# A two-layer graph block on one core: layer-norm statistics of x moved to ScalarE, the inverse deviation moved behind the first product, raw first-layer passes moved out of the edge counting

## The chip, the core and the metric

The kernel runs on one core of a Trainium2 chip. The core has five engines with their own instruction queues: PE (TensorE, matrix products), DVE (VectorE), ACT (ScalarE), POOL (GpSimd) and SP (SyncE, which here only issues DMAs). They meet only through semaphores. The metric is the device time of one execution in microseconds, smaller is better.

## The reference

`x` is 256 nodes by 512 features, and `src`, `dst` are 4352 edges (17 per partition and side, 34 tiles of 128). Cut to what matters:

```python
def _layernorm(x, axis=-1, eps=1e-05):
    m = jnp.mean(x, axis=axis, keepdims=True)
    v = jnp.var(x, axis=axis, keepdims=True)
    return (x - m) / jnp.sqrt(v + eps)

# layer 0, on h = max(_layernorm(x), 0)
h = h @ W + b
adj = zeros(256, 256); adj[row, col] = 1; adj[col, row] = 1; adj = adj + eye
adj = adj / max(adj.sum(axis=1), 1)
out = dw[0]*h; cur = h
for i in range(3): cur = adj @ cur; out = out + dw[i+1]*cur
x = x + relu(out)
# layer 1, on h = max(_layernorm(x), 0): a graph convolution of width 2048 with relu, one back to 512,
# each with W1, b1 or W2, b2, then every group of 64 features is divided by its norm
x = x + layer1(h)
```

## The kernel before

Nodes are two tiles of 128 (`t` = 0, 1). What follows is in the order in which the work depends on itself; every engine's program is written out by hand, and an engine runs its instructions strictly in that order, so a wait holds back everything behind it on the same engine.

**Counting.** DVE turns the edges into one-hot rows (`onehot(g)`, line 515, ten instructions, seven of four edge tiles and three of two), POOL having made the index row. PE multiplies source and destination one-hots of each edge tile `q` into `ps_count` (line 754, two matmuls per tile, 68 in all), which gives the matrix of edge counts. Twelve filler matmuls (`keep_warm`, line 741) run on PE ahead of it.

**Statistics of x.** DVE makes `bn_stats`, `bn_aggr` and `var_eps` of each tile (lines 526 to 530) behind its third one-hot instruction. POOL makes `rstd = var_eps ** -0.5` and `shift = -mean * rstd` (lines 305, 307). ACT makes `work = Relu(rstd * x + shift)` (line 370, semaphore `h0_done`).

**First layer.** PE transposes `work` (line 763) behind edge tiles 11 and 15, ACT copies the result to `h0t` (line 374), and PE multiplies it with the raw fp32 weights: four passes per node tile, one for each block of 128 features, into `ps_q[t]`, which ACT has seeded with the bias (line 365). The passes of tile 0 stand behind edge tiles 19, 23, 27 and 31; those of tile 1 stand in the chain that follows (`q_part`).

```python
    if q in (11, 15):
        t = (q - 11) // 4
        pe.wait_ge(h0_done, t + 1)
...
    if q in (19, 23, 27, 31):
        q_part(0, (q - 19) // 4, (q - 15) // 4)
...
q_part(1, 0, 2)
```

**The chain after counting.** ACT and DVE copy the counts to `count_b` (lines 379, 535). PE adds the transpose (`ps_tr`, lines 778, 782). DVE makes `s_adj` and its row sums (line 539), the reciprocal `r_inv`, and `r_w3`, `r_hi`, `r_lo` (lines 543 to 551). The polynomial in the adjacency matrix takes two rounds of products (`times_poly`, line 798). `b_hi`, `b_lo` are the high and low halves of the polynomial, `node_hi`, `node_lo` (`q_hi` on ACT, line 383; `q_lo` on DVE, line 562) those of the first layer's output. Their products into `ps_bq` (line 717, twelve matmuls of 512 columns, called the `bq` products below) give `out`. PE waits for `deg_done` ahead of them, because the degrees (`ps_deg`) lie in the same banks. Each of the two `q_hi`, `q_lo` steps needs all four passes of its tile.

**After the chain.** PE spreads `dinv` (line 828), DVE scales the count matrix with it (line 588), ACT splits it (`m_hi`, line 430), DVE takes the rest (`m_lo`, line 592), and then forms the sum `x + relu(out)` (line 596) and its statistics. The aggregation products, and then the two wide products of layer 1, keep PE busy to the end. ACT splits the weights of layer 1 on the side (`split_hi(u, c)`, line 357, each one 128x512), POOL makes the low halves (`split_lo`, line 313), SP loads the units into four buffers (`raw`). The one-hots lie in the last two of these, so units 2 and 3 are loaded only when the counting has ended; unit 4 waits until both tiles of the first layer are done (`q_ps_done`).

Of the kernel before, what the change touches and what calls it, by code (L numbers as in the profile page):

```python
# [51 lines left out]
def gnn_block(nc, x, src, dst, w, b, dw, w1, b1, w2, b2, out):  # L52
# [19 lines left out]
    WARM_START = 12  # L72
# [9 lines left out]
    with ExitStack() as ctx:  # L82
        def sb(name, shape, dt=F32):
            return ctx.enter_context(nc.sbuf_tensor(name, shape, dt))

        def sem(name):
# [46 lines left out]
        stats = sb("stats", [P, NT, 6])  # L133
        mean_var = sb("mean_var", [P, NT, 2])
# [3 lines left out]
        shift = sb("shift", [P, NT])  # L138
# [7 lines left out]
        r_w3 = sb("r_w3", [P, NT])  # L146
# [19 lines left out]
        ps_deg = [ps[0][:, 0:2], ps[1][:, 0:2]]  # L166
# [47 lines left out]
        eye_done, var_done, shift_done, onehot_done, r_w_done, s_done, r_done = (  # L214
            sem(n) for n in ("eye_done", "var_done", "shift_done", "onehot_done", "r_w_done", "s_done", "r_done"))
# [73 lines left out]
        def _(pool):  # L289
# [6 lines left out]
            nc.gpsimd.memset(dinv[:], 1.0).then_inc(consts_done, 1)  # L296

            pool.wait_ge(consts_done, 3)
# [50 lines left out]
        def _(act):  # L349
# [58 lines left out]
            q_hi(0)  # L408
            for t in range(NT):
                act.wait_ge(b_ps_done, t + 1)  # L410
                nc.scalar.activation(b_hi[:, t, :], ps_b[t][:, 0:N], ACT.Copy).then_inc(b_hi_done, 1)
            q_hi(1)
            for t in range(NT):
                act.wait_ge(deg_ps_done, t + 1)
                nc.scalar.activation(deg[:, t:t + 1], ps_deg[t][:, 0:1], ACT.Copy).then_inc(deg_done, 1)
# [66 lines left out]
        def _(dve):  # L482
# [38 lines left out]
            onehot(0)  # L521
            onehot(1)
            onehot(2)
            for t in range(NT):
                dve.wait_ge(x_in[t], 16)
                n_stats = mine(nc.vector.bn_stats(stats[:, t, :], x_sb[:, t, :]))
                dve.wait_ge(dve_own, n_stats)
                n_aggr = mine(nc.vector.bn_aggr(mean_var[:, t, :], stats[:, t, :]))
                dve.wait_ge(dve_own, n_aggr)
                nc.vector.tensor_scalar(var_eps[:, t:t + 1], mean_var[:, t, 1:2], EPS, None,  # L530
                                        ALU.add).then_inc(var_done, 1)
            for g in range(3, len(GROUPS)):
                onehot(g)
            dve.wait_ge(counted, ET)
# [12 lines left out]
            nc.vector.tensor_scalar(r_w3[:], r_inv[:], dw_sb[:, 3:4], None, ALU.mult).then_inc(r_w_done, 1)  # L547
            dve.wait_ge(r_w_done, 1)
            nc.vector.tensor_copy(r_hi[:], r_w3[:]).then_inc(r_hi_done, 1)
            dve.wait_ge(r_hi_done, 1)  # L550
            n_lo = mine(nc.vector.tensor_tensor(r_lo[:], r_w3[:], r_hi[:].bitcast(F32), ALU.subtract))
            nc.vector.tensor_scalar(poly_hi[:, 1, :], s_adj[:, 1, :].bitcast(F32), r_hi[:, 1:2].bitcast(F32), None,
                                    ALU.mult).then_inc(poly_hi_done[1], 1)
            dve.wait_ge(dve_own, n_lo)
            for t in range(NT):
                nc.vector.tensor_scalar(poly_lo[:, t, :], s_adj[:, t, :].bitcast(F32), r_lo[:, t:t + 1], None,  # L556
                                        ALU.mult).then_inc(poly_lo_done, 1)
            nc.vector.tensor_scalar(r_w0[:], row_sum[:], dw_sb[:, 0:1], None, ALU.mult).then_inc(r_w0_done, 1)

            def q_lo(t):  # L560
                dve.wait_ge(q_hi_done, t + 1)
                nc.vector.tensor_tensor(node_lo[:, t, :], ps_q[t][:], node_hi[:, t, :].bitcast(F32),
                                        ALU.subtract).then_inc(q_lo_done, 1)
# [16 lines left out]
            q_lo(0)  # L580
            for t in range(NT):
                dve.wait_ge(b_hi_done, t + 1)
                nc.vector.tensor_tensor(b_lo[:, t, :], ps_b[t][:, 0:N], b_hi[:, t, :].bitcast(F32),
                                        ALU.subtract).then_inc(b_lo_done, 1)
            q_lo(1)
# [127 lines left out]
        def _(pe):  # L713
# [37 lines left out]
            for q in range(ET):  # L751
# [6 lines left out]
                if q in (11, 15):  # L758
                    t = (q - 11) // 4
# [7 lines left out]
                if q in (19, 23, 27, 31):  # L767
                    q_part(0, (q - 19) // 4, (q - 15) // 4)
# [182 lines left out]
```

## Time and profile before

| what | value |
|---|---|
| time, median of 3 runs | 101.36 us (100.47 to 104.87) |
| time of the profiled execution | 100.7 us |
| its span, first to last instruction | 98.5 us |
| mean granted TensorE clock | 0.968 |
| PE busy | 84.1 us (85%) |
| DVE busy | 42.9 us (44%) |
| ACT busy | 48.9 us (50%) |
| POOL busy | 49.1 us (50%) |

Busy time is an average over stages with different limits: until about 43 us the engines hand work to one another, and from there to 88.8 us PE works without a pause. The 2.2 us between the time and the span lie outside the first and the last instruction.

### The profile page before, as it was taken

How to read it: one execution, taken by the hardware profiler on the slowest of the kernel's cores; microseconds unless marked ns; L12 is line 12 of the kernel's file. 1: busy time of each engine (PE TensorE's matmuls, PEld its weight loads, DVE VectorE, ACT ScalarE, POOL GpSimd, SP SyncE). 2: the span in 40 equal slices, each digit the busy share in tenths (PEclk: the TensorE clock that was granted, in tenths of full speed). 3: DMA queues.
4: the chain of work that ended last, by engine and by line, in shares of the span. 5: the costliest groups of instructions: out<-in, count | busy, mean ns of one | idle time of the engine just before them, and what ended most of it. 6: DMA issues, size and time to landing. Idle time of an engine off the chain costs nothing.

```text
span 98.5 us, 1561 instructions
## 1 busy us (share of the span) xinstructions
PE 84.1 (85%) x555; PEld 71.0 (72%) x555; DVE 42.9 (44%) x103; ACT 48.9 (50%) x106; POOL 49.1 (50%) x53
## 2 busy tenths in 40 slices
PE   5995579988989979999999999999999999998000
PEld 4673365742658656989999999999999999997000
DVE  5899990029871399850320111111011111126980
ACT  3207086016769842779986667773322233345300
POOL 5008800000999502999999999999940000000050
PEclk9999999999999996699999999999999999999985
DMA  2699600008947950019391920000000000000014
GB/s 37 139 366 411 233 0 7 0 7 276 385 187 243 408 205 0 0 40 366 57 366 58 330 77 0 0 0 0 0 0 7 0 0 0 0 0 0 0 53 160
DMA packets 6232, 10.88 MB, mean 110 GB/s; under 512 B 705, under 2 KB 1233, under 8 KB 6226
## 3 DMA queue, kind: packets, MB, share of 16 engines
q1 hardware_dynamic: 5938, 10.78, 31.6%
q8 instruction: 4, 0.07, 0.3%
q10 hardware_dynamic: 288, 0.02, 0.2%
q14 instruction: 2, 0.02, 0.0%
HBM read 10.27 MB, written 0.52 MB: 110 GB/s over the span
## 4 chain that ended last, share of the span: by engine, by line
PE 69%; DVE 15%; ACT 4%; POOL 4%; issue 2%; DMA 2%; DVEq 0%; ACTq 0%; POOLq 0%
PE bank L717 59%; PE bank L754 4%; DVE raw L515 4%; PE bank L798 2%; POOL shift L307 2%; POOL rstd L305 2%; DMA edge_i<-in_src 2%; PE bank L923 2%; DVE temp L695 1%; ACT work L370 1%; DVE s_adj L539 1%; DVE bank L588 1%; DVE stats L600 1%; ACT node_hi L441 1%; DVE poly_lo L592 1%
## 5 line engine op out<-in xcount | busy, mean ns | idle before, releaser
L313 POOL TENSOR_TENSOR wt_lo<-raw,wt_hi 128x512 fp32r<-128x512 f32 x32 | 40.2, 1316 | 12.5 <-DVE poly_lo L556 12.5
L643 DVE TENSOR_TENSOR z_lo<-bank,z_hi 128x256 fp32r<-128x256 f32 x16 | 6.8, 424 | 34.9 <-ACT z_hi L462 34.9
L357 ACT ACTIVATE wt_hi<-raw 128x512 fp32r<-128x512 f32 x32 | 18.2, 627 | 0.0
L717 PE MATMUL bank<-feat_hi,wt_hi 128*128 128x256 f32 x64 | 16.1, 284 | 0.2 <-ACT feat_hi L447 0.2
L717 PE MATMUL bank<-feat_hi,wt_lo 128*128 128x256 f32 x64 | 16.0, 283 | 0.0
L456 ACT ACTIVATE bank<-bank,bias 128x256 f32<-128x256 f32 x16 | 7.2, 447 | 17.1 <-PE bank L717 17.1
L717 PE MATMUL bank<-wt_hi,z_lo 128*128 128x256 f32 (+1 forms) x48 | 15.4, 320 | 0.0
L717 PE MATMUL bank<-wt_hi,z_hi 128*128 128x256 f32 (+1 forms) x48 | 15.3, 319 | 0.0
L717 PE MATMUL bank<-wt_lo,z_hi 128*128 128x256 f32 (+1 forms) x48 | 15.2, 318 | 0.0
L717 PEld LDWEIGHTS bank<-feat_hi,wt_hi 128*128 128x128 f32 x64 | 12.2, 191 | 0.4 <-issue 0.4
L717 PEld LDWEIGHTS bank<-feat_hi,wt_lo 128*128 128x128 f32 x64 | 12.3, 192 | 0.0
L345 POOL TENSOR_TENSOR work<-temp,x_sb 128x256 f32<-128x256 f32 x2 | 1.4, 722 | 20.9 <-DVE temp L695 20.9
L717 PE MATMUL bank<-feat_lo,wt_hi 128*128 128x256 f32 x64 | 10.1, 283 | 0.0
L515 DVE TENSOR_TENSOR raw<-edge_b,column 128x2048 bf16<-128x2048 bf16 (+1 forms) x10 | 9.9, 1057 | 0.1
L754 PEld LDWEIGHTS bank<-raw 128*128 128x128 bf16 x68 | 7.2, 106 | 3.7 <-issue 2.3
L754 PE MATMUL bank<-raw 128*128 128x256 bf16 x68 | 9.7, 295 | 0.0
L717 PEld LDWEIGHTS bank<-wt_hi,z_hi 128*128 128x128 f32 x48 | 9.1, 190 | 0.8
L717 PEld LDWEIGHTS bank<-wt_hi,z_lo 128*128 128x128 f32 x48 | 9.1, 189 | 0.6
L717 PEld LDWEIGHTS bank<-wt_lo,z_hi 128*128 128x128 f32 x48 | 9.0, 188 | 0.7
L717 PEld LDWEIGHTS bank<-feat_lo,wt_hi 128*128 128x128 f32 x64 | 8.8, 192 | 0.0
L717 PE MATMUL bank<-raw,temp 128*128 128x512 f32 x16 | 8.1, 596 | 0.0
L462 ACT ACTIVATE z_hi<-bank 128x256 fp32r<-128x256 f32 x16 | 6.1, 384 | 1.3
(123 smaller groups left out, 107.4 us busy)
## 6 DMA issues: line engine op xcount, KB each, us to landing
raw<-in_L_gnn_W SPq DMA_DIRECT2D x9, 1024.0 KB, 6.2
x_sb<-in_x SPq DMA_DIRECT2D x2, 256.0 KB, 3.9
out<-work SPq DMA_DIRECT2D x4, 128.0 KB, 1.8
z_sb<-in_L_gnn_b SPq DMA_DIRECT2D x1, 256.0 KB, 5.3
edge_i<-in_dst ACTq DMA_DIRECT2D x1, 17.0 KB, 1.7
edge_i<-in_src SPq DMA_DIRECT2D x1, 17.0 KB, 2.0
dw_sb<-_L_gnn_diffusion_weights ACTq DMA_DIRECT2D x1, 2.0 KB, 3.7
bias_rows<-in_L_gnn_b SPq DMA_DIRECT2D x1, 8.0 KB, 7.1
```

The source lines that it names most:

```text
L305: nc.gpsimd.tensor_tensor(rstd[:, at], var_eps[:, at], minus_half[:, at], ALU.pow).then_inc(rstd_done, 1)
L307: nc.gpsimd.tensor_scalar(shift[:, at], mean_var[:, t, 0:1], rstd[:, at], -1.0, ALU.mult, ALU.mult).then_inc(shift_done, 1)
L313: nc.gpsimd.tensor_tensor(wt_lo[:, slot[u], c, :], raw[:, u % RAW, c, :], wt_hi[:, slot[u], c, :].bitcast(F32), ALU.subtract).then_inc(lo_ ...
L357: nc.scalar.activation(wt_hi[:, slot[u], c, :], raw[:, u % RAW, c, :], ACT.Copy).then_inc(hi_done[u], 1)
L456: nc.scalar.activation(ps_z[j % ZR][:, 0:N], ps_z[j % ZR][:, 0:N], ACT.Relu, bias=bias1[:, j:j + 1]).then_inc(z_relu_done, 1)
L462: nc.scalar.activation(z_hi[:, j % ZR, :], ps_z[j % ZR][:, 0:N], ACT.Copy).then_inc(z_hi_done, 1)
L515: nc.vector.tensor_tensor(onehots[:, q % ONEHOTS:q % ONEHOTS + n].rearrange("p t s (v d) -> p (t s) v d", d=2), edge_b[:, q:q + n].rearran ...
L643: nc.vector.tensor_tensor(z_lo[:, j % ZR, :], ps_z[j % ZR][:, 0:N], z_hi[:, j % ZR, :].bitcast(F32), ALU.subtract).then_inc(z_lo_done, 1)
L717: last = nc.tensor.matmul(bank, stationary, moving, start=start and i == 0, stop=stop and i == len(terms) - 1, skip_group_check=skip_group ...
L754: last = nc.tensor.matmul(ps_count[s][:, 0:N], onehots[:, q % ONEHOTS, 0, s * P:(s + 1) * P], onehots[:, q % ONEHOTS, 1, :], start=q == 0, ...
L798: last = nc.tensor.matmul(banks[m][:, 0:N], s_adj[:, c, at], part[:, c, :], start=False, stop=c == NT - 1 and part is poly_lo, skip_group_ ...
L923: last = nc.tensor.matmul(ps_out[k][:, t * HALF:(t + 1) * HALF], m_t[:, s, t * P:(t + 1) * P], (node_hi, node_lo)[low][:, s, halves[k]], s ...
```

## The change

Statistics: DVE no longer touches x in the counting. ACT sums each tile with an accumulating Copy, turns the sum into `minus_mean`, makes `work = Relu(x - mean)` without the inverse deviation, and sums the squares of `x - mean` with an accumulating Square that writes into `ps_q`. From these it makes `var_eps`; POOL takes the power of both tiles at once. The deviation `std` (reciprocal of `rstd`, on DVE) scales the bias that is seeded into `ps_q`, and `rstd` is applied where the product is split (`q_hi`, `q_lo`). Order: the transposes stand behind edge tiles 15 and 19; no raw pass stands in the counting; tile 0's four passes take the places that tile 1's had and one more, and tile 1's four stand behind the degree products. The degrees lie in bank 3, so PE no longer waits for `deg_done`. The last `bq` products are grouped by output tile. There are 14 filler matmuls at the start instead of 12. `r_w3` is folded into `r_hi` and `r_lo`.

```diff
-    WARM_START = 12
+    WARM_START = 14
...
-        ps_deg = [ps[0][:, 0:2], ps[1][:, 0:2]]
+        ps_deg = [ps[3][:, 2 * t:2 * t + 2] for t in range(NT)]
...
-            for t in range(NT):
-                at = slice(t, t + 1)
-                pool.wait_ge(var_done, t + 1)
-                nc.gpsimd.tensor_tensor(rstd[:, at], var_eps[:, at], minus_half[:, at], ALU.pow).then_inc(rstd_done, 1)
-                pool.wait_ge(rstd_done, t + 1)
-                nc.gpsimd.tensor_scalar(shift[:, at], mean_var[:, t, 0:1], rstd[:, at], -1.0, ALU.mult,
-                                        ALU.mult).then_inc(shift_done, 1)
+            pool.wait_ge(var_done, 1)
+            nc.gpsimd.tensor_tensor(rstd[:], var_eps[:], minus_half[:], ALU.pow).then_inc(rstd_done, 1)
...
-            act.wait_ge(bias0_in, 16)
+            for t in range(NT):
+                act.wait_ge(x_in[t], 16)
+                nc.scalar.activation(work[:, t, :], x_sb[:, t, :], ACT.Copy,
+                                     accum_out=x_total[:, t:t + 1]).then_inc(x_total_done, 1)
+                act.wait_ge(x_total_done, t + 1)
+                nc.scalar.activation(minus_mean[:, t:t + 1], x_total[:, t:t + 1], ACT.Copy,
+                                     scale=-1.0 / D).then_inc(minus_mean_done, 1)
+                act.wait_ge(minus_mean_done, t + 1)
+                nc.scalar.activation(work[:, t, :], x_sb[:, t, :], ACT.Relu,
+                                     bias=minus_mean[:, t:t + 1]).then_inc(h0_done, 1)
             act.wait_ge(q_written, 1)
             for t in range(NT):
-                nc.scalar.activation(ps_q[t][:], bias0, ACT.Copy).then_inc(q_seeded, 1)
-
-            for t in range(NT):
-                act.wait_ge(rstd_done, t + 1)
-                act.wait_ge(shift_done, t + 1)
-                nc.scalar.activation(work[:, t, :], x_sb[:, t, :], ACT.Relu, bias=shift[:, t:t + 1],
-                                     scale=rstd[:, t:t + 1]).then_inc(h0_done, 1)
+                nc.scalar.activation(ps_q[t][:], x_sb[:, t, :], ACT.Square, bias=minus_mean[:, t:t + 1],
+                                     accum_out=square_total[:, t:t + 1]).then_inc(x_squared, 1)
+            act.wait_ge(x_squared, NT)
+            act.wait_ge(consts_done, 4)
+            nc.scalar.activation(var_eps[:], square_total[:], ACT.Identity, bias=eps[:],
+                                 scale=1.0 / D).then_inc(var_done, 1)
...
-            for c in range(DT):
+            for c in range(DT - 1):
                 split_hi(1, c)
             act.wait_ge(counted, ET)
             nc.scalar.activation(count_b[:, 0, :], ps_count[0][:, 0:N], ACT.Copy).then_inc(count_done[0], 1)
+            act.wait_ge(bias0_in, 16)
+            act.wait_ge(std_done, 1)
+            for t in range(NT):
+                nc.scalar.activation(ps_q[t][:], bias0, ACT.Copy, scale=std[:, t:t + 1]).then_inc(q_seeded, 1)
             def q_hi(t):
                 act.wait_ge(q_ps_done, t + 1)
-                nc.scalar.activation(node_hi[:, t, :], ps_q[t][:], ACT.Copy).then_inc(q_hi_done, 1)
+                nc.scalar.activation(node_hi[:, t, :], ps_q[t][:], ACT.Copy,
+                                     scale=rstd[:, t:t + 1]).then_inc(q_hi_done, 1)
...
-            onehot(0)
-            onehot(1)
-            onehot(2)
-            for t in range(NT):
-                dve.wait_ge(x_in[t], 16)
-                n_stats = mine(nc.vector.bn_stats(stats[:, t, :], x_sb[:, t, :]))
...
-            for g in range(3, len(GROUPS)):
+            for g in range(len(GROUPS)):
                 onehot(g)
+            dve.wait_ge(rstd_done, 1)
+            nc.vector.reciprocal(std[:], rstd[:]).then_inc(std_done, 1)
...
-                if q in (11, 15):
-                    t = (q - 11) // 4
+                if q in (15, 19):
+                    t = (q - 15) // 4
                     pe.wait_ge(h0_done, t + 1)
...
-                if q in (19, 23, 27, 31):
-                    q_part(0, (q - 19) // 4, (q - 15) // 4)
...
-            q_part(1, 0, 2)
+            q_part(0, 0, 2)
...
             times_poly(ps_srs, 0, [(srs_seeded[m], 1) for m in range(NT)], srs_ps_done)
-            q_part(1, 2, 3)
+            q_part(0, 2, 3)
             times_poly(ps_b, 1, [(base_done, m + 1) for m in range(NT)], b_ps_done)
-            q_part(1, 3, LAST)
+            q_part(0, 3, LAST)
...
-            pe.wait_ge(deg_done, NT)
...
+            q_part(1, 0, LAST)
```

PE in the counting, from the first edge tiles on, before (`raw` holds the one-hots, `eye,work` are the transposes, `raw,temp` a raw pass, since `h0t` lies in `temp`):

```order
L754 MATMUL bank<-raw 128x256 x24
L763 MATMUL bank<-eye,work 128x128 x4
L754 MATMUL bank<-raw 128x256 x8
L763 MATMUL bank<-eye,work 128x128 x4
L754 MATMUL bank<-raw 128x256 x8
L717 MATMUL bank<-raw,temp 128x512
L754 MATMUL bank<-raw 128x256 x8
```

and now, with the fillers ahead and behind (`ones_r`):

```order
L749 MATMUL bank<-ones_r 128x256 x14
L762 MATMUL bank<-raw 128x256 x32
L771 MATMUL bank<-eye,work 128x128 x4
L762 MATMUL bank<-raw 128x256 x8
L771 MATMUL bank<-eye,work 128x128 x4
L762 MATMUL bank<-raw 128x256 x20
L778 MATMUL bank<-ones_r 128x256 x2
L762 MATMUL bank<-raw 128x256 x8
```

The four raw passes, one behind every eight count matmuls, have left the counting, and the two groups of transposes stand eight count matmuls later.

PE around the `bq` products before (`ones_r,m_t` are the degrees):

```order
L717 MATMUL bank<-raw,temp 128x512
L717 MATMUL bank<-ones_r,m_t 128x2 x4
L717 MATMUL bank<-node_hi,b_hi 128x512 x2
L717 MATMUL bank<-node_hi,b_lo 128x512 x2
L717 MATMUL bank<-node_lo,b_hi 128x512 x2
L717 MATMUL bank<-node_hi,b_hi 128x512 x2
```

and now:

```order
L725 MATMUL bank<-raw,temp 128x512
L725 MATMUL bank<-ones_r,m_t 128x2 x4
L725 MATMUL bank<-raw,temp 128x512 x4
L725 MATMUL bank<-node_hi,b_hi 128x512 x2
L725 MATMUL bank<-node_hi,b_lo 128x512 x2
L725 MATMUL bank<-node_lo,b_hi 128x512 x2
L725 MATMUL bank<-node_hi,b_hi 128x512
L725 MATMUL bank<-node_hi,b_lo 128x512
L725 MATMUL bank<-node_lo,b_hi 128x512
```

Four raw passes of tile 1 have come in between the degrees and the products.

ACT from the second polynomial round to `m_hi` (`poly_hi<-bank` of 128x512) before:

```order
L383 ACTIVATE node_hi<-bank 128x512
L411 ACTIVATE b_hi<-bank 128x256 x2
L383 ACTIVATE node_hi<-bank 128x512
L415 ACTIVATE deg<-bank 128x1 x2
L357 ACTIVATE wt_hi<-raw 128x512 x2
L420 ACTIVATE work<-eye,dinv 128x128 x2
L357 ACTIVATE wt_hi<-raw 128x512 x2
L427 ACTIVATE bank<-bank,r_inv 128x512 x2
L430 ACTIVATE poly_hi<-bank 128x512
```

and now:

```order
L355 ACTIVATE wt_hi<-raw 128x512
L423 ACTIVATE b_hi<-bank 128x256 x2
L394 ACTIVATE node_hi<-bank,rstd 128x512
L426 ACTIVATE deg<-bank 128x2
L394 ACTIVATE node_hi<-bank,rstd 128x512
L355 ACTIVATE wt_hi<-raw 128x512 x2
L433 ACTIVATE work<-eye,dinv 128x128 x2
L355 ACTIVATE wt_hi<-raw 128x512 x2
L440 ACTIVATE bank<-bank,r_inv 128x512 x2
L443 ACTIVATE poly_hi<-bank 128x512
```

What stands behind the second `node_hi` is the same, but that `node_hi` now waits for the four passes of tile 1 behind the degrees.

## Rows read from the trace of the kernel before

**Rows 1.** Page, part 4: the chain that ended last, share of the span by line.
```profile
PE bank L717 59%; PE bank L754 4%; DVE raw L515 4%; PE bank L798 2%; POOL shift L307 2%; POOL rstd L305 2%; DMA edge_i<-in_src 2%; PE bank L923 2%; DVE temp L695 1%; ACT work L370 1%; DVE s_adj L539 1%; DVE bank L588 1%; DVE stats L600 1%; ACT node_hi L441 1%; DVE poly_lo L592 1%
```

**Rows 2.** The same chain by time, 8 to 32 us: start, length, what.
```profile
8.63 1.46 POOL rstd L305
...
10.17 1.83 POOL shift L307
...
12.95 0.66 PE bank L763 x4
13.61 0.87 PE bank L754 x8
14.48 0.86 PE bank L717 x2
...
21.02 0.39 ACT count_b L379
```

**Rows 3.** Timeline of DVE, 0 to 36 us: start, length, what, count, idle before.
```profile
3.03 3.49 DVE L515 TENSOR_TENSOR raw<-edge_b,column 128x2048 bf16<-128x2048 bf16 x3
...
8.46 6.42 DVE L515 TENSOR_TENSOR raw<-edge_b,column 128x2048 bf16<-128x2048 bf16 x7
...
22.98 0.23 DVE L547 TENSOR_SCALAR r_w<-r_inv,dw_sb 128x2 f32<-128x2 f32 x1
...
32.92 0.76 DVE L588 TENSOR_TENSOR bank<-bank,m_t 128x256 f32<-128x256 f32 x2 [2.99 <-PE bank L828]
```

**Rows 4.** Timeline of PE, 0 to 44 us.
```profile
1.87 2.77 PE L741 MATMUL bank<-ones_r 128*128 128x256 bf16 x12
4.43 3.92 PE L754 MATMUL bank<-raw 128*128 128x256 bf16 x24
...
26.54 0.36 PE L798 MATMUL bank<-poly_hi,s_adj 128*128 128x256 f32 x1
...
29.39 0.73 PE L717 MATMUL bank<-node_hi,b_hi 128*128 128x512 f32 x2 [0.47 <-ACT deg L415]
...
32.27 0.61 PE L828 MATMUL bank<-work,ones_r 128*128 128x128 f32 x4
...
38.42 1.19 PE L717 MATMUL bank<-poly_hi,node_hi 128*128 128x256 f32 x4 [0.23 <-ACT node_hi L441]
```

**Rows 5.** Weight loads of the count matmuls: ns min/median/max, first and last start.
```profile
L754 PEld LDWEIGHTS bank<-raw x11: 102/147/147, 4.3 to 6.3; 128*128 128x128 bf16 x11
```

**Rows 6.** The same in 13.3 to 21 us.
```profile
L754 PEld LDWEIGHTS bank<-raw x36: 97/98/98, 13.3 to 20.6; 128*128 128x128 bf16 x36
```

**Rows 7.** Tile x_sb: issue of its two loads, and time to landing.
```profile
L268 SPq DMA_DIRECT2D x_sb<-in_x x2: 421/422/424, 1.2 to 1.6; - x2
...
DMA to landing us min/median/max: 3.5/3.9/4.3
```

**Rows 8.** Timeline of ACT, 0 to 48 us.
```profile
2.93 0.20 ACT L361 ACTIVATE ready<-ones_r 128x1 f32<-128x1 f32 x1
...
8.69 0.81 ACT L370 ACTIVATE work<-x_sb,shift,rstd 128x512 f32<-128x512 f32 x1
...
12.80 0.58 ACT L374 ACTIVATE temp<-bank 128x512 f32<-128x512 f32 x1
...
29.21 1.16 ACT L357 ACTIVATE wt_hi<-raw 128x512 fp32r<-128x512 f32 x2
30.25 0.70 ACT L420 ACTIVATE work<-eye,dinv 128x128 f32<-128x128 f32 x2
...
32.24 1.24 ACT L427 ACTIVATE bank<-bank,r_inv 128x512 f32<-128x512 f32 x2 [0.25 <-PE bank L717]
33.72 0.60 ACT L430 ACTIVATE poly_hi<-bank 128x512 fp32r<-128x512 f32 x1 [0.24 <-DVE bank L588]
```

**Rows 9.** Stretches: length, busy us of each engine (instructions), granted clock, DMA share, GB/s.
```profile
38.00:39.00 1.00, 0.77 (x4) 0.61 (x4) 0.93 (x3) 0.27 (x1) 0.00 (x0) 0.50 0.00 0
...
43.00:88.75 45.75, 45.75 (x338) 43.68 (x339) 8.74 (x22) 25.21 (x57) 29.51 (x24) 1.00 0.21 70
```

More of the change, by code:

```diff
@@ L137, in gnn_block @@
         rstd = sb("rstd", [P, NT])
-        shift = sb("shift", [P, NT])
+        std = sb("std", [P, NT])
         stats2 = sb("stats2", [P, NT, 6])
@@ L407, in _ @@
                                      scale=r_inv[:, t:t + 1]).then_inc(poly_hi_done[t], 1)
-            q_hi(0)
+            split_hi(1, DT - 1)
             for t in range(NT):
@@ L411, in _ @@
                 nc.scalar.activation(b_hi[:, t, :], ps_b[t][:, 0:N], ACT.Copy).then_inc(b_hi_done, 1)
+            q_hi(0)
+            act.wait_ge(deg_ps_done, NT)
+            nc.scalar.activation(deg[:], ps[3][:, 0:2 * NT].rearrange("p (t k) -> p t k", k=2)[:, :, 0],
+                                 ACT.Copy).then_inc(deg_done, NT)
             q_hi(1)
-            for t in range(NT):
-                act.wait_ge(deg_ps_done, t + 1)
-                nc.scalar.activation(deg[:, t:t + 1], ps_deg[t][:, 0:1], ACT.Copy).then_inc(deg_done, 1)
             for c in range(2):
@@ L546, in _, with first_lo @@
             dve.wait_ge(dw_in, 16)
-            nc.vector.tensor_scalar(r_w3[:], r_inv[:], dw_sb[:, 3:4], None, ALU.mult).then_inc(r_w_done, 1)
-            dve.wait_ge(r_w_done, 1)
-            nc.vector.tensor_copy(r_hi[:], r_w3[:]).then_inc(r_hi_done, 1)
+            nc.vector.tensor_scalar(r_hi[:], r_inv[:], dw_sb[:, 3:4], None, ALU.mult).then_inc(r_hi_done, 1)
             dve.wait_ge(r_hi_done, 1)
-            n_lo = mine(nc.vector.tensor_tensor(r_lo[:], r_w3[:], r_hi[:].bitcast(F32), ALU.subtract))
+            n_lo = mine(nc.vector.scalar_tensor_tensor(out=r_lo[:], in0=r_inv[:], scalar=dw_sb[:, 3:4],
+                                                       in1=r_hi[:].bitcast(F32), op0=ALU.mult, op1=ALU.subtract))
+            dve.wait_ge(dve_own, n_lo)
+            def first_lo(t):
+                nc.vector.tensor_scalar(poly_lo[:, t, :], s_adj[:, t, :].bitcast(F32), r_lo[:, t:t + 1], None,
+                                        ALU.mult).then_inc(poly_lo_done, 1)
+            first_lo(0)
             nc.vector.tensor_scalar(poly_hi[:, 1, :], s_adj[:, 1, :].bitcast(F32), r_hi[:, 1:2].bitcast(F32), None,
                                     ALU.mult).then_inc(poly_hi_done[1], 1)
[L554 to L557, printed above, removed]
+            first_lo(1)
             nc.vector.tensor_scalar(r_w0[:], row_sum[:], dw_sb[:, 0:1], None, ALU.mult).then_inc(r_w0_done, 1)
@@ L561, in q_lo @@
                 dve.wait_ge(q_hi_done, t + 1)
-                nc.vector.tensor_tensor(node_lo[:, t, :], ps_q[t][:], node_hi[:, t, :].bitcast(F32),
-                                        ALU.subtract).then_inc(q_lo_done, 1)
+                nc.vector.scalar_tensor_tensor(out=node_lo[:, t, :], in0=ps_q[t][:], scalar=rstd[:, t:t + 1],
+                                               in1=node_hi[:, t, :].bitcast(F32), op0=ALU.mult,
+                                               op1=ALU.subtract).then_inc(q_lo_done, 1)
             dve.wait_ge(r_w0_done, 1)
@@ L584, in _ @@
                                         ALU.subtract).then_inc(b_lo_done, 1)
+            q_lo(0)
             q_lo(1)
@@ L765, in _ @@
                     last.then_inc(h0t_ps_done, 1)
-                if q in (19, 23, 27, 31):
-                    q_part(0, (q - 19) // 4, (q - 15) // 4)
-            pe.wait_ge(h0t_done, NT)
-            for t in range(NT):
-                last = nc.tensor.matmul(ps_srs[t][:, 0:N], filler[:, 0:P], filler, start=True, stop=True)
-            last.then_inc(srs_written, 1)
+                if q == 29:
+                    pe.wait_ge(h0t_done, NT)
+                    for t in range(NT):
+                        last = nc.tensor.matmul(ps_srs[t][:, 0:N], filler[:, 0:P], filler, start=True, stop=True)
+                    last.then_inc(srs_written, 1)
             pe.wait_ge(ident_done, 1)
@@ L812, in _, with with_poly @@
                 product(ps_deg[t], [(m_t[:, s, t * P:(t + 1) * P], ones_r[:, 0:2]) for s in range(NT)], deg_ps_done)
[L813 to L824 removed]
+            q_part(1, 0, LAST)
+            def with_poly(s, t, l, r):
+                product(ps_bq[t][:], [(l[:, s, t * P:(t + 1) * P], r[:, s, :])],
+                        bq_ps_done if s == NT - 1 and r is node_lo else None,
+                        start=s == 0 and l is b_hi and r is node_hi, stop=s == NT - 1 and r is node_lo)
+            bq_terms = ((b_hi, node_hi, b_hi_done, q_hi_done), (b_lo, node_hi, b_lo_done, q_hi_done),
+                        (b_hi, node_lo, b_hi_done, q_lo_done))
+            for l, r, l_done, r_done in bq_terms:
+                pe.wait_ge(l_done, 1)
+                pe.wait_ge(r_done, 1)
+                for t in range(NT):
+                    with_poly(0, t, l, r)
+            for t in range(NT):
+                for l, r, l_done, r_done in bq_terms:
+                    pe.wait_ge(l_done, NT)
+                    pe.wait_ge(r_done, NT)
+                    with_poly(NT - 1, t, l, r)
             pe.wait_ge(dinv_eye_done, NT)
```

33 lines of the change are left out of this document (9 added, 24 removed).

## The prediction

> **What bounds the kernel now.** I read the chain that ended last first. The wide products take most of it [rows 1], and from 43 to 88.8 us PE is busy throughout [rows 9]; the change touches nothing there, so what counts is how much earlier that stage starts. Followed by time, the chain in the first 21 us goes through POOL's power and shift for tile 1 (1.46 and 1.83 us), ACT's Relu, the transposes at 12.95, and then PE without a pause, count matmuls and raw passes in turn, until ACT copies the counts at 21.02 [rows 2]. That moment, 21.02, is my mark C. The reader should see two things in those rows. PE stands still until 12.95 because the transposes for tile 1 stand ahead of 36 count matmuls in its queue. And four of the raw passes, 0.86 us each, lie on the path in the counting although nothing needs them there. DVE is no bound after 14.9: its last seven one-hot instructions end at 8.46 + 6.42 [rows 3].
>
> **Part 1, the counting: C moves from 21.0 to 14.6.** DVE first. Three one-hots of four edge tiles take 3.49 us, and the seven others 6.42 [rows 3]; without the statistics between them the last ends at 3.03 + 3.49 + 6.42 = 12.9. Then PE. Its pace changes early in the run: twelve fillers go from 1.87 to 4.43, 0.213 us each [rows 4], which for 256 columns is the 1.2 GHz level, though the granted clock reads 1.00 in every stretch there. Until 6.3 the weight loads of the counts take 147 ns, later 98 [rows 5, 6], and eight counts take 0.87 us, 0.108 each, the 2.4 GHz level [rows 2]. The pace changes at about 6.5, with PE busy without a pause since the fillers began. Two more fillers start the counting 0.43 us later, but two counts then fall into the fast part, so 24 counts end at about 8.17 + 0.22 = 8.4 instead of 8.17 (the first 24 are busy until 8.35 [rows 4], of which the last 0.16 or so is pipeline). From there: 44 counts at 0.108 (4.8), two groups of transposes at 0.5 (0.66 in the row, of which the next matmul overlaps 0.16), two fillers (0.2), and 0.2 until ACT starts: 8.4 + 4.8 + 1.0 + 0.2 + 0.2 = 14.6. No one-hot comes late for that: the fourth is ready at 7.7 where PE wants it at 8.4, the last at 12.9 where PE wants it at 13.9.
>
> This holds if the transposes never wait. They are reached at 9.3 (tile 0) and 10.6 (tile 1). x is issued at 1.15 and 1.6 and lands 3.5 and 4.3 us after [rows 7], so at 4.7 and 5.9. Per tile ACT makes an accumulating Copy, a small op and a Relu with one operand from memory. A 128x512 pass takes 0.58 without such operands and 0.81 with two, so 0.7 with one, and a one-column op 0.20 [rows 8]. No row of ACT here has an accumulator. The bounds for one are 0, since the sum could come with the pass, and 0.3, half a pass more; I take 0.2, the one-column op, as reading one out is an op of that size. So 0.8 + 0.2 + 0.7 and two short waits is 1.8 per tile, and `h0_done` comes at 6.5 and 8.3, over 2 us early. Two Squares (0.9 each) and `var_eps` end at 10.3, the copies to `h0t` at 11.9, three weight splits at 13.5, 1 us before the count copy that stands behind them. POOL's power of both tiles runs beside the one-hots; twice the stretched 1.46 [rows 2] would end at 13.2, and `std` at 13.4, still ahead of C. Removing `shift` takes 1.83 us of POOL out of the path, and that is in the 6.4. Gain: **6.4 us**.
>
> **Part 2, four passes put on the path: +2.55 us.** ACT seeds the bias between the count copy and `srs_seed`, where it had idled until `s_adj`; that costs under 0.1. `r_hi` comes one op earlier (0.23 for `r_w` [rows 3], some 0.21 net). Tile 0's two passes behind the transpose, one behind each polynomial round, stand exactly where tile 1's stood and cost nothing new. The second round starts at 26.54 before [rows 4], so 0.21 earlier here in the old time, and from there PE has no gap: eight products, one pass and the degrees (2.3 us; 26.54 to 28.92 before, small gaps included), tile 1's four passes (4 x 0.86 = 3.45, by the pass of [rows 2]), twelve `bq` products. Before, the products ran from 29.39 to 32.27, after 0.47 of waiting for the degrees [rows 4], which now goes. So the last one moves by -0.21 - 0.47 + 3.45 and some -0.2 of small gaps: +2.55 against C. `q_hi`, `q_lo` of tile 1 (1.4 us together) are covered by tile 0's six products (6 x 0.24), barely; if the cover failed by 0.3 the sum would lose 0.3.
>
> **Part 3, ACT behind tile 1: +0.5 us.** The second `q_hi` now starts when tile 1's passes end, 11.2 after C by the same sum. Behind it on ACT stand two splits, the two small `dinv` ops, two splits, two relus, `m_hi`. These took 0.6, 1.04 (29.21 to 30.25), 0.59 (to 30.84), 1.04 and 1.24 [rows 8], so `m_hi` can start 15.7 after C. DVE has the scaled counts ready at 32.92 + 0.76 = 33.68 before [rows 3], or 12.66 + 2.55 = 15.2 after C. ACT is later by 0.5, and DVE waits with `m_lo`, the sum with x and all that follows. Lower bound 0, if ACT gets a pass sooner; upper bound 1.0, if each of the six passes with operands from memory takes 0.1 longer and two waits add up. Loads and POOL's low halves start earlier than before (units 2 and 3 at C, unit 4 when tile 1 is done), and stay covered.
>
> **The sum.** -6.4 + 2.55 + 0.5 = -3.35 on the profiled execution's own 100.7: 97.3 us (span 95.2). The profiled execution lies 0.7 under the median of the runs, 101.36. A change of under 2%, about 2 us here, can't be told from none for this kernel.
>
> **The rivals.**
>
> ACT is late (chance 0.13). The Trainium skill, ScalarE: Activation LUTs, section Rules for kernel authors, speaks against this change: it wants relu, add and multiply on VectorE, which it gives as faster per element. As a mechanism of this kernel: seven big ACT passes now stand ahead of the `h0t` copies and the splits, with 1 us to spare at C. If every accumulating pass took 0.5 more (four of them, 2.0 us), C would come 1.0 later, and with a later `std` and Part 3 at its upper bound another 0.5 to 1.0 is lost: 98.8 to 99.5, about no change. Against it: the known passes are 0.58 to 0.81 [rows 8].
>
> The tail does not wait (0.14). If Part 3 costs nothing and PE's slow stretch ahead of the wide products shrinks, more is won. The granted clock is 0.50 in 38 to 39 us, the 1.2 GHz level, after PE had had waits and fillers between 32.9 and 38.4; the aggregation's first products then take about 0.25 us apart [rows 4, 9], and three groups of four there cost 1.3 us more than at the full level. Without 0.5 and 1.3: 95.5. The work between the products and the aggregation is the same, so I expect that stretch again.
>
> PE stays at the low level through the counting (0.05, slower). If the rise came not at 6.5 but later, counts would go at 0.213 [rows 4] and lose 0.5 us for every us of delay; the gain of 3.35 is gone when the rise comes 6.7 us later, at 13.2, and if the whole counting ran so, 68 x 0.213 + 2.4 from 4.86 puts C at 22, and the time at 100.7 + 1.0 + 3.05 = 104.8. Against it: up to 8 us PE does the same work as before, without a gap, and after that it has fewer gaps than before.
>
> The passes leave the counting but nothing is won (0.02), the case in which the change doesn't do what it says: the one-hots, not PE, set C. They end at 12.9 at the pace of [rows 3]; only if they were stretched by over 3 us would this hold: 100.
>
> **How the numbers follow.** The forecast has 0.66 with its own range of 96.3 to 98.3: 0.5 either way for the pieces of Part 1, 0.5 for Part 3. Faster by over 2% is the forecast and the second rival: 0.80. Within 2%: 0.15, slower 0.05. The range reaches down to the second rival and up to the first: 95.5 to 99.5.
>
> **What would show it.** Right: the count copy on ACT at about 14.6; transposes without a wait; PE without a gap from the second polynomial round to the last `bq` product; ACT going straight from relu to `m_hi`, with DVE waiting for it; the wide products starting at about 39.6 instead of 43. Wrong: PE waiting for ACT ahead of the transposes, the count copy standing late behind the splits, weight loads of 147 ns beyond 7 us, or a longer stretch at 0.50 ahead of the wide products.

## The result and the profile after

The changed kernel takes 96.44 us (median of 4 runs, 96.37 to 96.50) against 101.0 for the kernel before, a ratio of 0.955, 95% interval 0.950 to 0.959. The forecast was 97.3 in a range of 95.5 to 99.5. The profiled execution took 96.4 with a span of 94.3; the one before had 100.7 and 98.5. Every ratio here is against runs of the kernel before made beside it, and it leaves out executions over 1.5% above the fastest of their kernel, which the medians keep.

The chain of waits by line, page of the changed kernel, beside [rows 1]:

```profile
PE bank L725 59%; DMA raw<-in_L_gnn_W 10%; ACT wt_hi L355 4%; PE bank L804 3%; PE bank L936 2%; DVE temp L703 2%; DVE stats L608 1%; DVE bank L620 1%; DVE x_sb L604 1%; ACT bank L440 1%; SPq L270 1%; DVE poly_lo L600 1%; ACT node_hi L394 1%; ACT temp L488 1%; ACT work L433 1%
```

POOL's power and shift have left the chain. A DMA has come in, which I had not named. The same chain by time (start, length, what) shows where, beside [rows 2]:

```profile
3.04 9.43 DMA raw<-in_L_gnn_W
...
12.49 1.24 ACT wt_hi L355 x3
...
14.07 0.37 ACT count_b L385
...
20.46 4.75 PE bank L725 x14
...
25.24 0.69 ACT node_hi L394
25.93 1.04 ACT wt_hi L355 x2
...
29.71 0.52 ACT poly_hi L443
...
38.83 45.77 PE bank L725 x336
```

The load of unit 1 lands at 12.47, ACT makes three splits of it, and the count copy stands behind them. From the second polynomial round PE has no gap until tile 1's passes end, ACT goes from `q_hi` to `m_hi` (`poly_hi` L443), and the wide products start at 38.83 instead of 42.98, with the same 45.77 us. The last line of the same view of the kernel before, to compare:

```profile
42.98 45.77 PE bank L717 x336
```

ACT's timeline in the counting (start, length, what, idle before), beside [rows 8]:

```profile
4.79 0.63 ACT L362 ACTIVATE work<-x_sb 128x512 f32<-128x512 f32 x1 [1.66 <-DMA x_sb<-in_x]
5.33 0.19 ACT L362 ACTIVATION_READ_ACCUMULATOR work<-x_sb 128x1 f32 x1
5.55 0.20 ACT L365 ACTIVATE minus_mean<-x_total 128x1 f32<-128x1 f32 x1
...
7.39 0.72 ACT L368 ACTIVATE work<-x_sb,minus_mean 128x512 f32<-128x512 f32 x1
8.02 0.67 ACT L372 ACTIVATE bank<-x_sb,minus_mean 128x512 f32<-128x512 f32 x1
...
9.55 0.30 ACT L376 ACTIVATE var_eps<-square_total,eps 128x2 f32<-128x2 f32 x1
...
12.49 1.67 ACT L355 ACTIVATE wt_hi<-raw 128x512 fp32r<-128x512 f32 x3 [1.46 <-DMA raw<-in_L_gnn_W]
14.07 0.36 ACT L385 ACTIVATE count_b<-bank 128x256 bf16<-128x256 f32 x1
```

An accumulator is read out by an op of its own, 0.19 us. `h0_done` comes at 6.5 and 8.1. The 1.46 us of idle time ahead of the splits is time that the statistics did not need.

DVE's timeline, beside [rows 3]:

```profile
2.92 9.84 DVE L528 TENSOR_TENSOR raw<-edge_b,column 128x2048 bf16<-128x2048 bf16 x10
13.35 0.17 DVE L537 RECIPROCAL std<-rstd 128x2 f32<-128x2 f32 x1 [0.60 <-POOL rstd L306]
13.71 0.42 DVE L539 CAST count_b<-bank 128x256 bf16<-128x256 f32 x1 [0.19 <-PE bank L762]
...
28.51 0.76 DVE L596 TENSOR_TENSOR bank<-bank,m_t 128x256 f32<-128x256 f32 x2 [1.80 <-PE bank L841]
30.26 0.69 DVE L600 TENSOR_TENSOR poly_lo<-bank,poly_hi 128x512 fp32r<-128x512 f32 x1 [0.98 <-ACT poly_hi L443]
30.87 0.68 DVE L604 TENSOR_TENSOR x_sb<-bank,x_sb 128x512 f32<-128x512 f32 x1
```

DVE's count copy at 13.71 tells when the counting ended; ACT's, 0.36 later, is mark C. Below I use two marks: C, and the start of the sum with x, which before stood at 21.02 and 34.96 and is now at 14.07 and 30.87. The second mark before:

```profile
34.96 0.68 DVE L596 TENSOR_TENSOR x_sb<-bank,x_sb 128x512 f32<-128x512 f32 x1
```

PE and its weight loads, beside [rows 4 to 6]:

```profile
4.66 3.99 PE L762 MATMUL bank<-raw 128*128 128x256 bf16 x32
8.49 0.60 PE L771 MATMUL bank<-eye,work 128*128 128x128 f32 x4
...
27.87 0.61 PE L841 MATMUL bank<-work,ones_r 128*128 128x128 f32 x4
```

```profile
L762 PEld LDWEIGHTS bank<-raw x68: 95/98/99, 4.6 to 13.3; 128*128 128x128 bf16 x68
```

The transposes start without a wait. Before, PE had stood 1.21 and 1.87 us ahead of them:

```profile
9.56 0.66 PE L763 MATMUL bank<-eye,work 128*128 128x128 f32 x4 [1.21 <-ACT work L370]
...
12.95 0.66 PE L763 MATMUL bank<-eye,work 128*128 128x128 f32 x4 [1.87 <-ACT work L370]
```

These 3.08 us and the four passes of 0.86 that left the counting make 6.5 of the 6.95 by which C moved. All 68 count loads now take 98 ns: in this execution PE was at its 2.4 GHz level from the first count on, which before it reached only at about 6.5.

### The profile page after: what moved, and what is told of

Same layout as the page of the kernel before. It is cut to its first block, busy times and chain, and to the rows that moved or that the text cites. A ratio compares the mean times of both kernels' runs of the same rounds, so it can differ in the third digit from the quotient of the medians.

```text
span 94.3 us, 1570 instructions
## 1 busy us (share of the span) xinstructions
PE 81.9 (87%) x557; PEld 69.9 (74%) x557; DVE 41.6 (44%) x97; ACT 52.2 (55%) x116; POOL 48.3 (51%) x51
## 4 chain that ended last, share of the span: by engine, by line
PE 64%; DMA 10%; DVE 10%; ACT 8%; SPq 2%; issue 2%; DVEq 0%
PE bank L725 59%; DMA raw<-in_L_gnn_W 10%; ACT wt_hi L355 4%; PE bank L804 3%; PE bank L936 2%; DVE temp L703 2%; DVE stats L608 1%; DVE bank L620 1%; DVE x_sb L604 1%; ACT bank L440 1%; SPq L270 1%; DVE poly_lo L600 1%; ACT node_hi L394 1%; ACT temp L488 1%; ACT work L433 1%
## 5 line engine op out<-in xcount | busy, mean ns | idle before, releaser
L762 PE MATMUL bank<-raw 128*128 128x256 bf16 x68 | 8.3, 273 | 0.1
L762 PEld LDWEIGHTS bank<-raw 128*128 128x128 bf16 x68 | 6.5, 98 | 1.2 <-DVE raw L528 0.5
L306 POOL TENSOR_TENSOR rstd<-var_eps,minus_half 128x2 f32<-128x2 f32 x1 | 3.3, 3322 | 7.9 <-ACT var_eps L376 7.9
```

What stands on the lines that cost most here:

```text
L306: nc.gpsimd.tensor_tensor(rstd[:], var_eps[:], minus_half[:], ALU.pow).then_inc(rstd_done, 1)
L762: last = nc.tensor.matmul(ps_count[s][:, 0:N], onehots[:, q % ONEHOTS, 0, s * P:(s + 1) * P], onehots[:, q % ONEHOTS, 1, :], start=q == 0, ...
```

## The experiments

Theory 1: on PE's queue the work is the same wherever the raw passes stand, and what was won is the standing still of PE until POOL's `shift` and ACT's Relu let the transposes go. Theory 2: the raw passes in the counting were the cost, and moving them out is the gain.

**The passes alone.** The kernel before with its statistics, and only the passes moved:

```diff
-                if q in (19, 23, 27, 31):
-                    q_part(0, (q - 19) // 4, (q - 15) // 4)
...
-            q_part(1, 0, 2)
+            q_part(0, 0, 2)
...
+            q_part(1, 0, LAST)
             pe.wait_ge(deg_done, NT)
```

(`q_hi(0)`, the degrees and `q_lo(0)` stand behind `b_hi` and `b_lo`, as in the changed kernel.)

> The kernel before with its statistics untouched, and only the raw passes moved: none in the counting, tile 0's in the gaps, tile 1's four behind the degrees. Theory 1 (PE's queue is full from the transposes on, so a pass costs 3.45 us for four wherever it stands; the gain came from the earlier h0): the count copy on ACT comes at 17.6 instead of 21.0, the last bq product 2.5 us later against it, ACT's tail 0.4 later, so 100.2 us, within 1% of before. Theory 2 (the passes in the counting were what was on the path): about 97.4 us, most of the gain.

Measured: 100.74 us, ratio 0.996 (0.990 to 1.001). ACT and DVE in its timeline:

```profile
17.45 0.38 ACT L379 ACTIVATE count_b<-bank 128x256 bf16<-128x256 f32 x1 [1.26 <-PE bank L754]
```

```profile
34.47 0.68 DVE L596 TENSOR_TENSOR x_sb<-bank,x_sb 128x512 f32<-128x512 f32 x1
```

C comes 3.57 us earlier, but the sum with x only 0.49. What leaves the counting comes back in the chain. Theory 2 falls.

**The statistics alone.** The changed kernel with the passes, transposes, `q_hi` and `q_lo` put back; the bias of tile 0 is not added:

```diff
-                if q in (15, 19):
-                    t = (q - 15) // 4
+                if q in (11, 15):
+                    t = (q - 11) // 4
...
+                if q in (19, 23, 27, 31):
+                    q_part(0, (q - 19) // 4, (q - 15) // 4)
...
-            q_part(0, 0, 2)
+            q_part(1, 0, 2)
...
-            q_part(1, 0, LAST)
```

> The changed kernel with its statistics, and the passes, transposes and q_hi, q_lo put back where they stood before. Tile 0's bias seed is left out, since std comes too late for it. Theory 1: the count copy moves from 14.1 to about 16.9, the last bq product comes 3.45 us earlier against it and ACT's tail waits no more: 95.0 to 96.5 us, not slower than the changed kernel. Theory 2: the passes stand in the path again, 99.9 us.

Measured: 96.35 us, ratio 0.948 (0.937 to 0.959), all of the gain. Its marks:

```profile
17.66 0.38 ACT L385 ACTIVATE count_b<-bank 128x256 bf16<-128x256 f32 x1 [2.85 <-PE bank L761]
```

```profile
30.86 0.68 DVE L603 TENSOR_TENSOR x_sb<-bank,x_sb 128x512 f32<-128x512 f32 x1
```

C is 3.6 us later than in the changed kernel (0.8 later than expected; in this execution the fast pace came only at 6.7 us), and the sum with x starts at the same moment (30.86 and 30.87). So the place of the passes is worth nothing at this mark. (The profile is of the longest of its runs, 97.83 us; its stretch at a low clock, of the kind described below, starts at 33.9, behind both marks.) The statistics stand for all that this run keeps of the change: the sums on ACT, the Relu without the inverse deviation, the degrees in bank 3, the folded `r_w3` and the two fillers. What each of these gives by itself was measured only for `shift` and for the fillers.

**Fillers at the start.** `WARM_START = 12` in the changed kernel, and `WARM_START = 14` in the one before.

> The changed kernel with 12 fillers at the start instead of 14. Theory 1 (two more fillers made PE reach its fast pace before the counting): weight loads of the counts take 147 ns until about 6.5 us again, the counting ends at 14.2 to 14.4 instead of 13.7, 96.7 to 97.0 us. Theory 2 (the moment of the fast pace varies from execution to execution and has nothing to do with the fillers): 96.4 us within 0.2.

> The kernel before with 14 fillers instead of 12. Theory 1: weight loads of the first counts take 98 ns instead of 147, but the chain there goes through POOL's shift, so 100.6 us as before within 0.3. Theory 2: 147 ns until 6.5 us as before, the same time.

Measured: 96.85 us (ratio 0.956, 0.946 to 0.966) and 101.21 us (1.000, 0.994 to 1.006). The count loads until 6.4 us, first of the changed kernel with 12 fillers, then of the kernel before with 14:

```profile
L762 PEld LDWEIGHTS bank<-raw x11: 105/151/151, 4.4 to 6.3; 128*128 128x128 bf16 x11
```

```profile
L754 PEld LDWEIGHTS bank<-raw x16: 98/98/151, 4.6 to 6.4; 128*128 128x128 bf16 x16
```

That looks like theory 1 of these runs, but the passes alone, with 12 fillers, has the early rise, and a run with 14 (two splits, below) the late one:

```profile
L754 PEld LDWEIGHTS bank<-raw x16: 98/98/147, 4.2 to 6.4; 128*128 128x128 bf16 x16
```

```profile
L763 PEld LDWEIGHTS bank<-raw x12: 98/151/151, 4.6 to 6.6; 128*128 128x128 bf16 x12
```

So the moment at which the clock rises differs between executions, and the number of fillers does not set it: the first load at the fast pace comes at 3.9, 5.3, 6.5 and 6.8 us in the profiles with 12 fillers, and from 4.4 to 6.7 in those with 14. It costs the changed kernel almost nothing: with the late rise C is at 14.16 instead of 14.07, since ACT's splits hold the count copy until then anyway.

**Two moves on ACT, and the changed kernel again.** On one chip: the changed kernel, then with two splits of unit 1 ahead of the count copy instead of three, then with the work behind the second `q_hi` put ahead of it, then with both:

```diff
-            for c in range(DT - 1):
+            for c in range(DT - 2):
                 split_hi(1, c)
...
+            split_hi(1, DT - 2)
             split_hi(1, DT - 1)
```

```diff
-            q_hi(1)
-            for c in range(2):
+            for c in range(DT):
                 split_hi(2, c)
             act.wait_ge(dinv_done, 1)
...
-            for c in range(2, DT):
-                split_hi(2, c)
+            q_hi(1)
```

> The changed kernel once more, on the chip of the next three, as what they are compared with: 96.4 us within 0.5. If the granted clock ahead of the wide products varies from execution to execution, this profile may show a stretch at 0.50 there that the first one did not.

> Two weight splits of unit 1 instead of three ahead of the count copy on ACT, the third one behind the second polynomial round. Theory 1 (the count copy waits behind three splits that start only when unit 1 has landed, at 12.5): it starts when the counting ends, 13.7 instead of 14.1, and 0.3 to 0.4 us are won. Theory 2 (something else, such as the seeds or the row sums, is as late): no difference beyond 0.1.

> The four splits of unit 2 and the two dinv ops put ahead of the second q_hi on ACT, where it stands idle for 3.1 us. Theory 1 (ACT between tile 1's passes and m_hi is on the path): m_hi starts when DVE has scaled the counts, 0.35 us earlier, and 0.3 to 0.4 us are won. Theory 2 (the dinv products on PE and the scaling on DVE hold the same time anyway): no difference; if unit 2 or dinv is late, up to 0.5 slower.

> Both moves together. Theory 1: they lie one behind the other on the same path and add up, 0.6 to 0.8 us less than the changed kernel. Theory 2: 0 to 0.2.

Measured: 97.39 us (96.64 to 98.40; ratio 0.960, 0.954 to 0.966), 97.29 (0.960, 0.955 to 0.966), 96.83 (0.957, 0.951 to 0.963) and 95.83 (0.947, 0.942 to 0.952). The last is faster than both kernels of this study and computes the whole block. The times of single runs scatter by up to 1.8 us, so the medians can't tell what each move is worth; the marks can tell more. DVE and ACT with the second move:

```profile
30.30 0.68 DVE L602 TENSOR_TENSOR x_sb<-bank,x_sb 128x512 f32<-128x512 f32 x1
```

```profile
29.06 0.60 ACT L441 ACTIVATE poly_hi<-bank 128x512 fp32r<-128x512 f32 x1 [0.58 <-DVE bank L594]
```

`m_hi` now waits for DVE, not DVE for ACT. From C (13.79) to the sum with x it is 16.51 us, against 16.80 in the changed kernel: 0.29 won, as expected of theory 1. With both moves it is 16.51 again (13.87 to 30.38). The first move by itself stays undecided. Its count copy:

```profile
14.19 0.38 ACT L385 ACTIVATE count_b<-bank 128x256 bf16<-128x256 f32 x1 [0.60 <-PE bank L763]
```

It no longer waits behind the splits, but in this execution the clock rose late and the counting itself ended then. With both moves the copy started at 13.87, when the counting ended, although unit 1 let the splits start only at 12.71; behind three splits, which took 1.58 us in the changed kernel, it would have started at about 14.3 (an estimate). Both moves together win 0.46 us at the sum with x (30.38 against 30.84 in the changed kernel on this chip), less than the expected 0.6 to 0.8. The 1.56 us between the two medians is more than that, because the low stretches described next fell differently: runs with a mean granted clock of 0.963 or more took 95.81 to 95.90 us with both moves, against 96.64 (one run) in the changed kernel on this chip and 96.37 to 96.50 in its first four runs.

The scatter has a cause that the profiles show. Stretches of PE (length, busy, granted clock, DMA share, GB/s), the changed kernel first, then the same kernel on the second chip:

```profile
36.00:37.00 1.00, 0.71 (x4) 1.00 0.02 8
```

```profile
33.00:34.00 1.00, 1.00 (x4) 0.50 0.00 0
36.00:37.00 1.00, 1.00 (x6) 0.50 0.00 0
38.00:39.00 1.00, 1.00 (x8) 0.62 0.00 0
```

The second execution ran from 31.9 to 38.8 us at the 1.2 GHz level, the first not at all. From the sum with x to the first wide product the one took 9.12 us (30.84 to 39.96), the other 7.96. In the kernel before, with 0.50 from 37.4 to 40.9 (38 to 39 of it in [rows 9]), it was 8.02, and 7.96 with two splits, where the low stretch was 33.4 to 36.9. What such a stretch costs goes by how far it reaches past the moment at which the low half of layer 1's input for tile 0 (`h1_lo`, DVE L628) lets PE go on: 36.3 in the changed kernel, 5.4 us behind the sum with x. Up to 0.5 us past it, it cost at most 0.06 us; 1.2 us past it (shift on ACT, below) 0.36; 2.0 us past it (the kernel before with 14 fillers) 0.75; and 2.5 us or more past it 1.1 to 1.2.

**The squares twice.** Both Squares of the changed kernel are made a second time:

```diff
             act.wait_ge(x_squared, NT)
+            for t in range(NT):
+                nc.scalar.activation(ps_q[t][:], x_sb[:, t, :], ACT.Square, bias=minus_mean[:, t:t + 1],
+                                     accum_out=square_total[:, t:t + 1]).then_inc(x_squared, 1)
+            act.wait_ge(x_squared, 2 * NT)
```

> The changed kernel with both Squares of the statistics made twice, 1.4 us more on ACT ahead of the copies to h0t. Theory 1 (ACT stands idle for 1.5 us ahead of the weight splits, which wait for the load of unit 1, so ACT's statistics have that much to spare): the count copy at 14.1 as before, the time as that of the changed kernel within 0.3. Theory 2 (the first rival: ACT's statistics bind the counting): 0.5 to 1.4 us more, the count copy at 14.6 to 15.5, or PE waiting for h0t ahead of the last counts.

Measured: 96.95 us, ratio 0.960 (0.954 to 0.966). That is 0.5 over the median of the changed kernel's first four runs and 0.4 under that on the second chip; the profile shows a low stretch that cost 1.1 us. At a mean granted clock of 0.964 it took 96.57 and 96.61, against 96.38 to 96.50 at 0.964 to 0.966. ACT:

```profile
12.47 1.67 ACT L355 ACTIVATE wt_hi<-raw 128x512 fp32r<-128x512 f32 x3
14.05 0.36 ACT L389 ACTIVATE count_b<-bank 128x256 bf16<-128x256 f32 x1
```

1.4 us more of statistics fill the idle time ahead of the splits, C stays, and so does the sum with x (30.85). The first rival falls.

**Shift on ACT.** The kernel before, with POOL's `shift` made by two small ops on ACT:

```diff
-                pool.wait_ge(rstd_done, t + 1)
-                nc.gpsimd.tensor_scalar(shift[:, at], mean_var[:, t, 0:1], rstd[:, at], -1.0, ALU.mult,
-                                        ALU.mult).then_inc(shift_done, 1)
...
+                nc.scalar.activation(ready[:], mean_var[:, t, 0:1], ACT.Copy,
+                                     scale=rstd[:, t:t + 1]).then_inc(shift_done, 1)
+                act.wait_ge(shift_done, 2 * t + 1)
+                nc.scalar.activation(shift[:, t:t + 1], ready[:], ACT.Copy, scale=-1.0).then_inc(shift_done, 1)
...
```

> The kernel before with shift made by two one-column ops on ACT instead of one on POOL, and nothing else changed. Theory 1 (POOL's op of one column, stretched to 1.8 us beside the one-hots, held the transposes and with them PE's queue): the second Relu starts at 10.6 instead of 12.1, the transposes at 11.4 instead of 12.95, the count copy at 19.5 instead of 21.0, and 1.3 to 1.6 us are won. Theory 2 (the transposes are held by what stands ahead of them on PE, or by DVE): no difference beyond 0.3.

Measured: 100.03 us (98.99 to 100.60) against 100.78, ratio 0.983 (0.975 to 0.990): faster, but a gain of 2% is neither reached nor excluded. The profiled execution took 100.6, the longest of its runs. Its transposes and stretches of PE:

```profile
11.59 1.12 PE L765 MATMUL bank<-eye,work 128*128 128x128 f32 x4
```

```profile
11.00:12.00 1.00, 1.00 (x6) 0.50 0.31 113
13.00:14.00 1.00, 1.00 (x7) 0.50 0.00 0
```

The transposes start 1.36 us earlier, as expected. But after PE had stood from 7.7 to 9.7, the granted clock fell to 0.50 between 10.8 and 14, and the count copy came at 20.85. So theory 1 has its first two steps in the profile, and not the third. The runs bear it out: the lowest, 98.99, had a mean granted clock of 0.967, and the kernel before took 100.57 and 100.68 beside it at 0.966 and 0.967, so 1.6 to 1.7 us are won where the clock is the same. The profiled run had 0.952. Why the clock fell there, and not in the kernel before, where PE stands as well, is not shown.

**More fillers ahead of the aggregation.** `WARM_NORM = 12, 10` on top of both moves.

> The two moves on ACT together, and more fillers on PE ahead of the aggregation (12 and 10 instead of 8 and 6), in places where PE stands idle for 0.6 and 0.5 us. Theory 1 (the granted clock falls to 0.50 because of those idle places): no stretch at 0.50 in the profile, the runs closer together than before, 95.3 to 95.9 us. Theory 2 (it falls from execution to execution whatever stands there): a stretch at 0.50 in the profile, or runs over 97 us as often as before; where it falls, ten fillers at the low level take 0.8 us longer and may hold the aggregation up.

Measured: 95.95 us (95.67 to 96.68), ratio 0.951 (0.945 to 0.956), against 0.947 for both moves without them. The profiled execution shows no low stretch:

```profile
33.00:34.00 1.00, 0.91 (x8) 1.00 0.00 0
36.00:37.00 1.00, 1.00 (x9) 1.00 0.04 8
```

The time is the same. Whether the fillers keep the clock up, or this execution was without a fall as the first of the changed kernel was, one profile can't tell. The mean granted clocks on record lean to the fillers: 0.979 to 0.980 in four of the six runs with them, at most 0.966 in the six without. But those six ran on another chip, and on this chip the kernel before reached 0.978 or more in five of eleven runs with the old fillers. It stays open. Nothing was won by it in any case, since with both moves the low stretch ended early enough to cost 0.01 us.

## Why the prediction was right

Direction, mechanism and size held. Term by term, from the two profiled executions:

**Part 1, C.** Predicted 14.6, measured 14.07: 6.95 us won instead of 6.4. Sizes were off in both directions, so that the sum came nearer than its pieces. The counting ended at 13.7, 0.9 earlier than worked out. About half of that is the clock: PE was at its fast pace by 4.6 instead of 6.5. I had taken the moment of one execution for a property of the kernel, and the runs with 12 and 14 fillers show that it is none. The other half was sized too long without it: in the two runs with a late rise (12 fillers, two splits) the transposes were reached at 8.8 to 8.9 instead of 9.3 and the counting ended at 14.16 and 14.19, not 14.6. The reading that no one-hot comes late failed too: at the fast pace PE reached two of them before they were made. PE's weight loads of the changed kernel:

```profile
6.46 0.77 PEld L762 LDWEIGHTS bank<-raw 128*128 128x128 bf16 x8 [0.18 <-DVE raw L528]
7.60 0.77 PEld L762 LDWEIGHTS bank<-raw 128*128 128x128 bf16 x8 [0.37 <-DVE raw L528]
```

On the other side, the splits on ACT, which I let end at 13.5 with "1 us" to spare, ended at 14.1, because unit 1 landed only at 12.47; I had costed ACT's own ops and not the load that the first split waits for. The ops themselves were sized right: `h0_done` at 6.5 and 8.1 (said: 6.5 and 8.3), 0.19 for reading an accumulator (0.2), `var_eps` ending at 9.85 (10.3).

The power on POOL took 3.32 us beside the one-hots, and 0.72 alone:

```profile
1.39 0.72 POOL L302 TENSOR_TENSOR rstd<-dinv,minus_half 128x2 f32<-128x2 f32 x1
...
10.00 3.32 POOL L306 TENSOR_TENSOR rstd<-var_eps,minus_half 128x2 f32<-128x2 f32 x1 [7.89 <-ACT var_eps L376]
```

It ended 0.56 us after the last one-hot (12.76), and `std` at 13.5 was still in time, as the sum had it. That the sum's "twice the stretched 1.46" gave nearly the same end (13.2) was luck, since the power was held until the one-hots were over: in eight profiles it started after the start of a one-hot and ended 0.55 to 0.56 us behind the last one. With 12 fillers it started at 9.86, 0.09 us ahead of the next one-hot, and was not held at all:

```profile
9.86 0.73 POOL L306 TENSOR_TENSOR rstd<-var_eps,minus_half 128x2 f32<-128x2 f32 x1 [7.74 <-ACT var_eps L376]
```

The Trainium skill, SBUF — State Buffer, section Who interferes with whom, says that a VectorE instruction with two inputs in SBUF contends with a GpSimd one that reads SBUF, and that the order of issue decides which of them is blocked; the one-hots are of that kind. The traces agree that the two contend, and that it hangs on the moment of the start (9.86 against 9.96 to 10.06). They show more than that: the power was held through several one-hots in a row, not one, while the one-hot behind the early power took its usual 1.22 us. In [rows 2] too, `shift` took 1.83 beside the one-hots, where that of tile 0, started 0.13 us ahead of them, had taken 0.26.

**Part 2, the passes in the chain.** From C to the `dinv` products on PE it was 32.27 - 21.02 = 11.25 before, and is 27.87 - 14.07 = 13.80 now: +2.55, as predicted. Tile 0's six products did cover `q_hi` and `q_lo` of tile 1. One piece of that sum is not a gain of its own: with only the passes moved and the wait for the degrees left in, PE does not stand there, so the four passes cover the 0.47 in any case; it was counted once, in the right total.

**Part 3, ACT's tail.** From C to the sum with x it was 13.94 and is 16.80, so 0.31 beyond Part 2, predicted 0.5. The run with the work moved ahead of `q_hi` gives 0.29 of it back.

**The sum.** -6.95 + 2.55 + 0.31 = -4.09 at the sum with x, and -4.15 at the wide products; predicted -3.35. The rest is the stage between, 7.96 against 8.02. The profiled execution of the changed kernel had no low stretch ahead of the wide products, which the prediction had expected again; on the second chip, with a long one in the profile, the same kernel took 97.39. So how near 96.44 lies to the forecast is in part the luck of the execution, and the marks ahead of the stretch are the better test.

**The rivals.** ACT late: answered by the squares made twice. The tail that does not wait: its 0.5, measured as 0.31, was not given here, and its 1.3 for the clock was mis-sized, since the stretch of the kernel before ended at 40.9, 0.5 us after `h1_lo` of tile 0 had let PE go on (40.4); what such a stretch costs lies between 0 and 1.2, by where it falls. PE at the low level through the counting: in no run. One-hots as the bound: they ended at 12.76 and the counting at 13.7, so the one-hots did not set C, though they held PE for 0.55 us early on; the splits on ACT did, by 0.36. What I had not listed is what the change is worth in parts, and my first paragraph counted the passes in the counting as a loss of their own. The two runs with one part each put all of the gain with the statistics. The passes alone gave 0.49 at the sum with x, and beside the statistics 0.01.

## What to carry to other kernels

When an engine's queue is full from some point on, moving its work within the queue moves the wait and not the end; look for what makes the full engine stand still ahead of that point, here in part a one-column op that took 1.83 us beside the one-hots and 0.26 when it started ahead of them. A step that moves up by 7 us finds loads that were early until then: check the landing of each one that it passes, not only the ops. And compare two profiled executions by marks that lie ahead of any stretch in which the clock differs, since such a stretch was worth up to 1.2 us here, more than either of the two small moves.

## What the runs showed of the hardware

PE's first microseconds run at the 1.2 GHz level (fillers 0.213 us apart) while the granted clock in the rows reads 1.00; the rise came between about 3.9 and 6.8 us in different executions, early and late with 12 fillers as with 14. A second low stretch, this one shown as 0.50, came ahead of the wide products in the kernel before and in ten of the eleven later profiles (all but the last run's), for 3.4 to 6.8 us, at different places; of two executions of the changed kernel one had it and one not. What sets either was not found. A two-column power on POOL took 0.7 us by itself and 3.3 to 3.5 us in the seven profiles in which it started around 10.0, just after the start of a one-hot on DVE.
